# Cross-attention on one core: the values' last term in 64-row tiles, and scores and looks in one run of the loop

## The edit

- The fifth term of the values (`cr` x `wvrl`) reads only the 64 rows that hold the high part of the rest. Within a chunk these rows are now the upper half of the partitions for the first 256 keys and the lower half for the second 256 (`rest_parts`); the load and the split of the rest into high and low follow that in two pieces. The fifth terms of a chunk's four tiles are issued together behind the other four, two by two, one from each half and each to its own bank. The last chunk keeps its five 128-row terms.
- In a step of the loop the order on TensorE was keys, values, scores, looks, attend, looks, scores; it is now keys, values, scores, looks, looks, scores, attend. In the first step of a pair `attend_chunk` stays between the looks and the second scores.
- The order of the bank ring, and of VectorE's and ScalarE's work, is changed to match.

```diff
@@ -81,7 +81,20 @@
 def new_values(p, g):
 
     c = p * NCH + g - NCH - 2
-    return (2 * c, 2 * c + 1) if 0 <= c < NCH else ()
+    return c if 0 <= c < NCH else None
+
+
+def groups_of(c):
+
+    return (2 * c, 2 * c + 1)
+
+
+def rest_parts(c):
+
+    first, second = slice(0, REST), slice(REST, P)
+    if c == NCH - 1:
+        return ((0, keys_of(c), first, second),)
+    return ((0, CHUNK // 2, second, first), (CHUNK // 2, CHUNK, first, second))
 
 
 def next_chunk(g):
@@ -374,19 +387,16 @@
                 ahead = p + 1 < PAIRS
                 if ahead:
                     takes(("keys", p + 1, next_chunk(g)), klo, place(p + 1, next_chunk(g)) + 1)
-                for i in new_values(p, g):
+                for i in (groups_of(new_values(p, g)) if new_values(p, g) is not None else ()):
                     takes(("values", 1, i), vp_out, len(VG) + i + 1)
                 takes_scores(p * NU + 2 * g)
                 if ahead:
                     takes_looks(p + 1, next_chunk(g), 0)
+                    takes_looks(p + 1, next_chunk(g), 1)
                 if p and g == 0:
                     takes(("spread", p), mb_ready, p + 1)
-                if ahead and p and g == 2:
-                    takes(("den", p - 1), den_kept, p)
-                if ahead:
-                    takes_looks(p + 1, next_chunk(g), 1)
                 takes_scores(p * NU + 2 * g + 1)
-                if not ahead and g == 2:
+                if p and g == 2:
                     takes(("den", p - 1), den_kept, p)
         quads_free = last_use[6]
 
@@ -459,18 +469,18 @@
 
             def context_in(i):
                 a, b = RAW[i]
-                for part in range(2):
-                    rows = P if part == 0 else REST
-                    sp.dma_start(raw[0:rows, a:b, part, :],
-                                 ctxT[part * P:part * P + rows, a * CHUNK:b * CHUNK].rearrange(
-                                     "p (c k) -> p c k", k=CHUNK)).then_inc(raw_in[i], 16)
+                sp.dma_start(raw[:, a:b, 0, :],
+                             ctxT[0:P, a * CHUNK:b * CHUNK].rearrange("p (c k) -> p c k", k=CHUNK)).then_inc(raw_in[i], 16)
+                for lo, hi, rows, other in rest_parts(a):
+                    sp.dma_start(raw[rows, a:b, 1, lo:hi],
+                                 ctxT[P:D_CTX, a * CHUNK:b * CHUNK].rearrange("p (c k) -> p c k", k=CHUNK)[:, :, lo:hi]).then_inc(raw_in[i], 16)
 
             sp.dma_start(wraw[:, 0:2, :], w_k).then_inc(kw_in, 16)
             context_in(0)
             sp.dma_start(wraw[:, 2:4, :], w_v).then_inc(vw_in, 16)
             sp.wait_ge(kw_in, 16)
             context_in(1)
-            sp.wait_ge(raw_in[0], 32)
+            sp.wait_ge(raw_in[0], 48)
             context_in(2)
             sp.dma_start(wimg[:, :, :], w_img.rearrange("(a p) n -> p a n", p=P)).then_inc(cw_in, 16)
             sp.dma_start(wprm[:, :, :], w_prompt.rearrange("(a p) n -> p a n", p=P)).then_inc(cw_in, 16)
...
@@ -616,13 +628,17 @@
             def context_hi(c):
                 cols = slice(c * CHUNK, c * CHUNK + keys_of(c))
                 if c < NCH - 1:
-                    act.wait_ge(raw_in[[a <= c < b for a, b in RAW].index(True)], 32)
-                    first, rest = raw[:, c, 0, :], raw[0:REST, c, 1, :]
+                    act.wait_ge(raw_in[[a <= c < b for a, b in RAW].index(True)], 48)
+                    first = raw[:, c, 0, :]
                 else:
                     act.wait_ge(xc_done, 1)
-                    first, rest = PV[:, 0:keys_of(c)], DEN[0:REST, 0:keys_of(c)]
+                    first = PV[:, 0:keys_of(c)]
                 act.activation(c1h[:, cols], first, ACT.Copy).then_inc(chi, 1)
-                act.activation(cr[0:REST, cols], rest, ACT.Copy).then_inc(chi, 1)
+                parts = rest_parts(c)
+                for lo, hi, rows, other in parts:
+                    rest = raw[rows, c, 1, lo:hi] if c < NCH - 1 else DEN[rows, lo:hi]
+                    ins = act.activation(cr[rows, c * CHUNK + lo:c * CHUNK + hi], rest, ACT.Copy)
+                ins.then_inc(chi, 1)
 
             weights_hi(0)
             context_hi(0)
@@ -716,12 +732,13 @@
                         keys_hi(p + 1, next_chunk(g))
                     if u:
                         exp_unit(u - 1)
+                    if g == 1 and p:
+                        sums_out(p - 1)
+                    if new_values(p, g) is not None:
+                        for i in groups_of(new_values(p, g)):
+                            values_out(1, i)
                     if g == 0 and p:
                         mb_copy(p)
-                    if g == 1 and p:
-                        sums_out(p - 1)
-                    for i in new_values(p, g):
-                        values_out(1, i)
                     exp_unit(u)
                     if g == 2 and p:
                         den_out_of_bank(p - 1)
...
@@ -970,23 +990,20 @@
                     if ahead:
                         keys_lo(p + 1, next_chunk(g))
                     if ahead and p and g == 0:
-                        look_max(p + 1, next_chunk(g), 0)
-                        look_max(p + 1, next_chunk(g), 1)
+                        for k in range(4):
+                            look_max(p + 1, next_chunk(g), k)
                     if u not in DIRECT:
                         sub_unit(u)
                     if ahead and not (p and g == 0):
-                        look_max(p + 1, next_chunk(g), 0)
-                        look_max(p + 1, next_chunk(g), 1)
+                        for k in range(4):
+                            look_max(p + 1, next_chunk(g), k)
+                    if ahead and g == NCH - 1:
+                        pair_max(p + 1)
                     if p and 3 <= g < 7:
                         invert(p - 1, g - 3)
                     if not ahead and g == 7:
                         den_copy()
-                    if ahead:
-                        look_max(p + 1, next_chunk(g), 2)
-                        look_max(p + 1, next_chunk(g), 3)
                     sub_unit(u + 1)
-                if p + 1 < PAIRS:
-                    pair_max(p + 1)
             normalise_last()
 
 
@@ -1211,19 +1228,31 @@
                     pe.wait_ge(*free_when[what])
                 return bank_at[what]
 
-            def values(half, g):
-
-                a, b = VG[g]
-                ps = bank_free("values", half, g)
+            def values(half, c):
+
                 cols = slice(half * 4 * XD, (half + 1) * 4 * XD)
-                for jt in range(a, b):
-                    r = rows_of(jt)
-                    keys = slice(jt * P, jt * P + r)
-                    o = ps[0:r, (jt - a) * 256:(jt - a) * 256 + 256]
-                    terms = ((c1h, wv1h), (c1h, wv1l), (c1l, wv1h), (cr, wvrh), (cr, wvrl))
-                    for t, (s, w) in enumerate(terms):
-                        ins = mm(o, s[:, keys], w[:, cols], start=(t == 0), stop=(t == len(terms) - 1))
-                ins.then_inc(vp_done, 1)
+                pair = groups_of(c)
+                whole = len(rest_parts(c)) == 1
+                for g in pair:
+                    a, b = VG[g]
+                    ps = bank_free("values", half, g)
+                    terms = ((c1h, wv1h), (c1h, wv1l), (c1l, wv1h), (cr, wvrh), (cr, wvrl))[:5 if whole else 4]
+                    for jt in range(a, b):
+                        r = rows_of(jt)
+                        keys = slice(jt * P, jt * P + r)
+                        o = ps[0:r, (jt - a) * 256:(jt - a) * 256 + 256]
+                        for t, (s, w) in enumerate(terms):
+                            ins = mm(o, s[:, keys], w[:, cols], start=(t == 0 and (whole or jt == a)), stop=(t == 4))
+                    if whole:
+                        ins.then_inc(vp_done, 1)
+                if not whole:
+                    for n in range(2):
+                        for g, (lo, hi, rows, other) in zip(pair, rest_parts(c)):
+                            jt = VG[g][0] + n
+                            ins = mm(bank_at["values", half, g][:, n * 256:n * 256 + 256], cr[rows, jt * P:(jt + 1) * P], wvrl[rows, cols],
+                                     start=False, stop=(n == 1))
+                            if n == 1:
+                                ins.then_inc(vp_done, 1)
 
             def keys(p, c):
 
@@ -1292,8 +1321,7 @@
                 keys(0, c)
                 if c == 0:
                     pe.wait_ge(wlo, 4)
-                values(0, 2 * c)
-                values(0, 2 * c + 1)
+                values(0, c)
                 if c == 0:
                     pe.wait_ge(qh_ready, 1)
                 looks(0, c, 0)
@@ -1390,23 +1418,19 @@
                     ahead, u = p + 1 < PAIRS, p * NU + 2 * g
                     if ahead:
                         keys(p + 1, next_chunk(g))
-                    for i in new_values(p, g):
-                        values(1, i)
+                    if new_values(p, g) is not None:
```

(28 more changed lines are left out.)

## The program it belongs to

```python
ctx = concat([context, prompt @ w_prompt, x @ w_img])    # 4416 keys x 192
q, k, v = x @ w_q, ctx @ w_k, ctx @ w_v                  # 8 heads of 64
sim  = einsum("bhid,bhjd->bhij", q, k) * 64 ** -0.5
attn = softmax(sim, axis=-1)
out  = einsum("bhij,bhjd->bhid", attn, v) @ w_out + b_out
```

## Where the time went without the edit

| | before |
|---|---|
| median of three runs | 430.29 us (430.02 to 430.48) |
| profiled execution, its span | 430.56 us, 428.5 us |
| TensorE matmuls (PE) busy | 414.9 us, 97% |
| VectorE (DVE) busy | 323.4 us, 75% |
| ScalarE (ACT) busy | 239.5 us, 56% |
| GpSimd (POOL) busy | 175.8 us, 41% |
| 68.8 to 116.7 us (pair 0): PE, DVE busy of 47.9 | 47.7, 42.1 us |
| 116.7 to 181.0 us (pair 1, with values): PE, DVE busy of 64.3 | 63.4, 48.8 us |
| 181.0 to 229.0 us (pair 2): PE, DVE busy of 48.0 | 47.8, 38.5 us |

### Profiler output for the unedited kernel

One profiled execution on the slowest core, in us unless ns is written; L12 is line 12 of the kernel. 1 busy time (PEld: TensorE's weight loads), 2 busy tenths in 40 slices (PEclk: granted clock), 3 DMA queues, 4 the chain that ended last, 5 costly groups with the idle time before them and its releaser, 6 DMA issues.

```text
span 428.5 us, 9077 instructions
## 1 busy us (share of the span) xinstructions
PE 414.9 (97%) x3601; PEld 338.1 (79%) x3601; DVE 323.4 (75%) x598; ACT 239.5 (56%) x452; POOL 175.8 (41%) x103
## 2 busy tenths in 40 slices
PE   8899999999999999999999899999899999999997
PEld 7788766666677887877666666677689999999997
DVE  4678628888967869758999667548459899998883
ACT  4766365444555454453445666535557857777650
POOL 1465004888665665726888678804100000000000
PEclk9999999999999999999999999999999999999999
DMA  7992000000000000001000000399202636660000
GB/s 239 233 282 68 0 2 2 2 1 2 2 2 2 0 2 2 0 12 41 2 0 2 2 2 2 108 315 370 88 2 68 215 137 210 210 208 2 2 2 25
DMA packets 18345, 30.63 MB, mean 71 GB/s; under 512 B 2368, under 2 KB 13888, under 8 KB 18304
## 3 DMA queue, kind: packets, MB, share of 16 engines
q1 hardware_dynamic: 18176, 29.79, 21.9%
q0 software_dynamic: 128, 0.26, 0.3%
HBM read 29.79 MB, written 0.26 MB: 70 GB/s over the span
## 4 chain that ended last, share of the span: by engine, by line
PE 88%; DVE 4%; DMA 3%; ACT 2%; issue 1%; POOL 1%; SPq 1%; DVEq 0%; POOLq 0%
PE bank L1342 14%; PE bank L1327 12%; PE bank L1236 10%; PE bank L1225 9%; PE bank L1570 6%; PE bank L1575 6%; PE bank L1571 6%; PE bank L1246 5%; DMA raw<-ctxT 3%; PE bank L1593 3%; PE bank L1592 3%; PE bank L1595 3%; PE bank L1434 2%; DVE ering L934 1%; PE bank L1540 1%
## 5 line engine op out<-in xcount | busy, mean ns | idle before, releaser
L890 DVE TENSOR_REDUCE mx<-bank 128x1 f32<-128x512 f32 (+1 forms) x144 | 87.6, 659 | 22.2 <-PE bank L1246 22.0
L934 DVE TENSOR_TENSOR ering<-bank,mb 128x512 f32<-128x512 f32 (+1 forms) x128 | 79.4, 664 | 23.3 <-PE bank L1327 18.6
L696 ACT ACTIVATE ering<-ering 128x512 f32<-128x512 f32 (+1 forms) x128 | 74.2, 614 | 26.3 <-DVE ering L934 26.1
L561 POOL TENSOR_TENSOR esum<-esum,ering 128x1024 f32<-128x1024 f32 (+1 forms) x32 | 74.4, 2325 | 15.5 <-ACT ering L696 12.5
L561 POOL TENSOR_TENSOR esum_odd<-esum_odd,ering 128x1024 f32<-128x1024 f32 (+1 forms) x26 | 61.0, 2345 | 28.0 <-ACT ering L696 26.6
L1342 PE MATMUL bank<-ering,v 128*64 128x256 f32 (+1 forms) x560 | 69.0, 386 | 2.0 <-ACT pvs L710 2.0
L1327 PE MATMUL bank<-qh,ks 64*128 64x256 f32 (+1 forms) x560 | 64.3, 289 | 0.9 <-DVE ering L934 0.8
L649 ACT ACTIVATE ks<-bank 128x512 fp32r<-128x512 f32 (+1 forms) x36 | 20.9, 580 | 71.6 <-PE bank L1236 71.6
L1342 PEld LDWEIGHTS bank<-ering,v 128*64 128x64 f32 (+1 forms) x560 | 37.3, 136 | 25.0 <-issue 5.1
L1327 PEld LDWEIGHTS bank<-qh,ks 64*128 64x128 f32 (+1 forms) x560 | 48.2, 184 | 10.4 <-issue 7.9
L1570 PE MATMUL bank<-xh,gu_l 128*128 128x256 f32 x180 | 47.2, 284 | 0.0
(11 more groups left out here) (216 smaller groups left out, 885.2 us busy)
## 6 DMA issues: line engine op xcount, KB each, us to landing
wgu<-exp_wgu SPq DMA_DIRECT2D x8, 1408.0 KB, 6.1
wd<-exp_wd SPq DMA_DIRECT2D x8, 640.0 KB, 7.4
wdt_s<-wdT SPq DMA_DIRECT2D x3, 1024.0 KB, 10.8
raw<-ctxT SPq DMA_DIRECT2D x3, 512.0 KB, 7.7
wgu<-base_wgu SPq DMA_DIRECT2D x1, 1408.0 KB, 6.1
raw<-ctxT SPq DMA_DIRECT2D x5, 256.0 KB, 7.7
wd<-exp_wd SPq DMA_DIRECT2D x16, 64.0 KB, 7.5
wd<-base_wd SPq DMA_DIRECT2D x1, 640.0 KB, 9.4
```

Source lines behind the costliest of these rows:

```text
L561: pool.tensor_tensor(acc_e, acc_e, ering[n % RING][0:r, :, part, :], ALU.add).then_inc(summed, 1)
L696: act.activation(e, e, ACT.Exp, scale=XD ** -0.5).then_inc(e_ready, 1)
L890: dve.tensor_reduce(mx[:, k, c:c + 1], bank_at["look", p, c, k][:, 0:keys_of(c)], AX_X, ALU.max).then_inc(pr_max, 1)
L934: dve.tensor_tensor(ering[u % RING][0:r, h, 0:n, :], bank_at["scores", u, h][0:r, 0:n * T].rearrange("p (n t) -> p n t", n=n), top_of, ALU ...
```

## On the chip

Run time went up by 3.3%.

The changed kernel takes 444.18 us (median of four, 443.54 to 444.57) against 430.15 us for the kernel before on the same chip: a ratio of 1.033 (95% interval 1.032 to 1.035), 14 us slower. The span of the profiled execution grew from 428.5 to 442.5 us.

The account below looks back on a forecast made before the run. The prediction took TensorE to bound the kernel where the change acts. From 430.3 us it took 10.2 us of savings and added 16.5 us of waits, 436.6 us; it predicted 436 us, range 429 to 441.

Parts of the forecast that it names:

- the wait of the second scores for their bank: Ordinary loop steps: TensorE idles some 0.75 us each, 0.55 us with values; 16 us over 23 steps.
- wait that the prediction read in the loop's first step: Loop's first step, already in the new order: waits 0.68 us on the first scores' subtraction, with shorter looks.
- Saved by the values' last terms side by side: Values in 16 chunks: four products become two side by side, saving 0.24 us a chunk, 3.8 us in all.
- the split of the first chunk: First chunk: its split into pieces gives back 0.3 us of the savings.
- Turns of the tile shape: Loop steps: three turns instead of four, about 0.2 us saved in each of 23 steps, 4.7 us.
- The attend's wait for the copy of the sums: Attend: its 2.0 us of waiting for this copy go, as the attend now stands later.
- The strongest way to the other side: Loop: VectorE subtracts sooner, waits shrink to 0.2 us a step; 10.2 us saved, 5 lost, 425 us; chance of faster 0.19.

## Looking back

### Why the prediction had the direction right and the size wrong

The main cause of the outcome, stated outright: in the new order the second scores of a step take a bank that the first scores of the same step still hold, and the 1.9 us of attend which had hidden this now come behind. The ring has seven banks, and from the keys to the fourth look a step without values fills exactly seven; the second scores then take the bank of the keys and the first bank of the first scores, which VectorE's subtraction (or, in some steps, ScalarE's exponential) has to release. With only the order put back the kernel took 428.5 us against 444.2 us; with the order kept and only the attend moved ahead of the second scores it took 431.5 us; and with half of the looks' keys left out, so that they fill two banks and nothing has to wait, the new order took 415.1 us and the old one 420.0 us. The new order with the old form of the values took 445.8 us, so that form is no part of the loss. The attend's place and the run of scores and looks carry at most the 3 us between 431.5 and 428.5 us; the rest is the wait for the bank, and where it is absent the new order is the faster one by 4.9 us.

- **Predicted: 436 us, 429 to 441; measured 444.2 us.** The side and the cause were forecast, the size was not: a loss of 5.7 us was forecast, 14 us came, outside the range.
- **The step that failed: the size of the wait of the second scores for their bank, "So TensorE idles some 0.75 us in each such step" and 0.55 us with values, "Over 23 steps that is 16 us".** A step without values lost 0.94 us: the turn of the tile shape that the new order saves is worth 0.18 us (5.33 against 5.15 us in the two kernels with half looks), so a step of 5.57 us would have been 5.39 us without a wait, and it was 6.33 us. With values it is about 0.67 us (8.24 us against 7.67 us with the old order, plus the 0.1 us of the turn). There are 24 steps of these two kinds, 16 without values and 8 with them, and not 23. Over the kernel the order cost 15.7 us. It saved some 3.6 us in turns, 0.9 us in the wait for the sums and 1.0 us in a wait of TensorE for the maxima `m` at the end of pair 2, and 0.8 us of its cost belong to a late step of pair 2 (last section). That leaves some 20.4 us of waits against the 16.5 us of the sum.
- **Why the wait is longer than 0.75 us.** The prediction let it end when the subtraction ends. In the trace after, the subtraction ends at 101.72 us, the load of the next weights starts at 101.83 us and the product at 101.86 us; in all 19 waits of the scores for VectorE the product starts 0.15 us after the release. The scores behind a wait also take 0.91 us up to the attend, where they take 0.80 us in the kernel with half looks that has no wait: their first two pairs of products start 0.20 us apart instead of 0.12 us. How much of this is the load of the weights, which elsewhere runs ahead of the product, is not shown. The 0.68 us of wait that the prediction read in the loop's first step is idle time counted from the modelled end of the looks; in the same count the waits after show 0.69 us where a step lost 0.94 us.
- **Saved by the values' last terms side by side, 3.8 us forecast less 0.3 us for the split of the first chunk: with the new form alone 1.8 us.** In the loop it is as forecast, 0.24 us a step (7.90 to 7.67 us, 8.48 to 8.24 us). In the first stage the prediction counted the same for eight chunks, and next to nothing came: from the first product of the keys to the loop's first step the kernels take 50.5 us before and 50.3 us after. A chunk there mostly takes 4.52 instead of 4.41 us, and one takes 6.87 instead of 7.38 us. As the fifth terms come last, both banks of values are released only behind the chunk, and the next keys, six banks further in this stage's ring of six, wait for ScalarE's copy (2.2 us in seven waits, where the kernel with the old form has none); the timeline of the first stage with the old order and the new values shows it:

```profile
20.33 1.09 ACT L662 ACTIVATE v<-bank 128x512 f32<-128x512 f32 x2 [1.56 <-PE bank L1258]
...
21.07 0.47 PE L1271 MATMUL bank<-c1h,wk1h 128*128 128x512 f32 x1 [0.31 <-ACT v L662]
```

- **Turns of the tile shape, 0.2 us each and 4.7 us in all: the price held, at 0.18 us.** In steps with values the new order saved only 0.09 us (7.42 to 7.33 us with half looks), so 16 steps without values and 8 with them give some 3.6 us. The Trainium skill, "TensorEngine Tiling (Array Packing)", section "Key Properties", says that a change of the tiling mode drains TensorE; the rows agree in so far as each turn costs time though nothing is waited for.
- **The attend's wait for the copy of the sums, 2.0 us, was to go as the attend stands later: 1.1 us of it stayed.** It was two waits, and one of them is in the last pair, whose order was not changed.
- **The strongest way to the other side, waits of 0.2 us as VectorE takes up the subtraction sooner, did not come.** VectorE was free: in a step of the kernel after it had idled 2.09 us before the keys' low part. Its start hangs on the chain from the end of the keys over ScalarE's copy and VectorE's low part, and is the same in both kernels: 1.35 us after the first scores begin (97.16 after 95.81 us, 101.04 after 99.69 us).

Put together, the prediction's sum of 436.6 us lacked 3.9 us of waits, 1.7 us of values, 1.1 us of the sums' wait, 1.1 us of turns and 0.8 us in pair 2, and it did not have the 1.0 us saved on `m`; that makes 444.2 us. The waits are what is left of the order's cost after the other terms, so this sum has to close. Counted step by step they are 16 times 0.94, 8 times 0.67 and 0.4 us in each first step of pairs 1 and 2, 21.2 us, which is 0.8 us more.

### What to carry to other kernels

Before products are moved together, count the tiles from a bank's use to its next use: if the ring comes round within the run, the work that stood between was not a gap but the cover for the release, and its length has to be compared with the whole chain of the release (here 2.2 us from the first scores to the second, by way of ScalarE and VectorE). Make the tiles share banks first, then regroup. And price a wait from the last issue before it to the next start: here 0.15 us lay between the release and the product, and the idle time that the profile shows (0.69 us) was less than what the step lost (0.94 us).

### What the runs showed of the hardware that was not expected

VectorE's product of the sums and their inverses (`ot`), whose two inputs both lie in SBUF, took 0.43 us in pair 2 of the kernel before and 1.49 us in the kernel after. GpSimd's additions in SBUF stood beside it in both. Before:

```profile
221.26 5.18 POOL L561 TENSOR_TENSOR esum<-esum,ering 128x1024 f32<-128x1024 f32 x2 [0.84 <-ACT ering L696]
...
223.76 0.43 DVE L954 TENSOR_TENSOR ot<-pvs,rden 128x256 f32<-128x256 f32 x1
```

The product began between the two additions (the first ended at 223.64 us, the second began at 223.78 us). VectorE and GpSimd in the timeline after:

```profile
233.50 4.90 POOL L573 TENSOR_TENSOR esum<-esum,ering 128x1024 f32<-128x1024 f32 x2 [1.63 <-ACT ering L712]
...
237.20 1.49 DVE L974 TENSOR_TENSOR ot<-pvs,rden 128x256 f32<-128x256 f32 x1
...
238.61 1.27 DVE L954 TENSOR_TENSOR ering<-bank,mb 128x512 f32<-128x512 f32 x2
...
240.03 0.49 PE L1275 MATMUL bank<-ks,qh 64*128 64x512 f32 x2 [0.58 <-DVE ering L954]
```

GpSimd's second addition had begun at 236.03 us and ends at 238.41 us; the product, begun at 237.20 us, ends at 238.69 us, 0.28 us later. In pairs 1 and 2 of all seven kernels measured here an addition had begun first in ten cases, and in each of them the product ended 0.27 to 0.29 us after that addition (it took 0.50 to 1.74 us). In the other four cases the product began first and took 0.43 us, and the addition beside it took 2.66 to 2.68 us where the median of all such additions is 2.38 us. In the kernel before the product took 1.72 us in pair 1, and no wait of TensorE stands there. The Trainium skill, "SBUF — State Buffer", section "Who interferes with whom", states that a VectorE instruction with two SBUF inputs contends with a GpSimd instruction that reads SBUF; the rows agree. Here the subtraction behind it came late, the second looks waited 0.58 us for its bank, and step 7 of pair 2 took 7.33 us where its like takes 6.53 us. With the attend moved between, the product took 1.51 us and the step 7.38 us, and with the old order it took 0.43 us and the step 5.80 us. The long step came in the three kernels with four whole looks side by side and in none of the other four. Which of the two engines comes first changed with the steps' length; whether this is chance in the timing or a property of the order was not tried.
